# Routing, sorting and scattering half of the tokens inside the stage before, and other starts for two phases of a mixture of experts

### What is the reference?

```python
# third stage: three levels of an MLP on a normalised input
u = layernorm(x)
for lev in range(3):
    u = gelu_tanh(u @ cms_w1[lev] + cms_b1[lev]) @ cms_w2[lev] + cms_b2[lev]
x = x + u
# fourth block, on the layer norm xf of that
logits = gelu(xf @ router_w1 + router_b1) @ router_w2 + router_b2
topk_p, topk_i = top_k(softmax(logits), 2)            # 8 experts, 2 per token
integrated, v = xf, 0
for _ in range(2):                                    # two iterations
    ctx = concat([integrated, v])
    shared = step(gelu(ctx @ shared_w1 + ..) @ shared_w2 + .., integrated, v)
    routed = sum over the 2 experts of weight * step(expert(ctx), integrated, v)
    halt = sigmoid(gelu(integrated @ halt_w1 + ..) @ halt_w2 + ..)
    integrated, v = blend(integrated, v, shared, routed, halt)
out = xf + integration_weight * (gelu(integrated @ refine_w1 + ..) @ refine_w2 + ..)
```

### Which lines change?

1. On POOL, the product fbiw, the two memsets of hT and the wait for the fill of the slots with zeros stand ahead of the third stage. On every engine the stage's pairs are written out, so that single pairs can hold other work.
2. The third pair (b = 4) also routes half 0: the variance, square root and reciprocal are taken for one half at a time; DVE's `r_norm` of sequences 0 to 3 stands behind and between the operations that make the next level's input; PE's `r_turn` of sequences 0 and 1 ends the second level, that of 2 and 3 stands inside the third, and the four `r_hidden` stand between the pair's two last products; ACT's four `r_gelu` end the pair.
3. The fourth pair (b = 6) also sorts half 0: PE's four `r_logits` follow the pair's transposes, DVE's `routes_0` does the route of four sequences in merged instructions, `hots(0)` follows, and `r_ranks(0)` and `sort(0)` stand in the first level. On POOL `moved(0)` (subtractions and additions of four sequences) stands between the normalisation and the low parts of the pair, and scatter 0 stands right behind the pair. Then come `moved(1)` and scatter 1.
4. Only half 1 is routed after the stage. Scatter 1 waits for two groups fewer on DVE. Sorting scratch and xnb lie elsewhere; the load of the fifth expert group, no longer that of the first, waits for the router to have read xnb.
5. For the expert groups that start phases 2 and 3 (LATE_STARTS, 32 and 46), SP issues the three loads of f, f+1 and f+2 at step f-3, behind that step's store; PE and ACT do the transposes and hidden layers of those groups at the end of step f-1; DVE does `elements` of f-2 and f-1 at that step as well, ahead of the updates that stand there.

```diff
+RANK_BANK = (0, 7)
+ROUTED_0, ROUTED = 5, 5 + 5 * (NSEQ // 2)
...
+LATE_STARTS = (32, 46)
+def turn_steps(s):
+    held = {g for f in LATE_STARTS for g in (f, f + 1, f + 2)}
+    middle = [("H", s + 2)] if s + 2 < NG and turned_in(s + 2) and not ({s + 2} & (held - {f + 2 for f in LATE_STARTS})) else []
+    end = [("T", s + 3)] if s + 3 < NG and turned_in(s + 3) and s + 3 not in held else []
+    if s + 1 in LATE_STARTS:
+        end = [("T", s + 1), ("H", s + 1), ("T", s + 2), ("H", s + 2), ("T", s + 3)]
+    return middle, end
...
-        xnb = TEMP[:, 0:NSEQ * SEQ].rearrange("p (a j d) -> p a j d", a=NSEQ, j=TILES)
-        tr_ = cut(TEMP, 8192 + 16 * (1 + 2 * EHID) + EXPERTS * 384 + 16 * 257)
+        xnb_0 = LX[:, 2 * SEQ:6 * SEQ].rearrange("p (a j d) -> p a j d", a=HSEQ, j=TILES)
+        xnb_1 = TEMP[:, 8 * SEQ:12 * SEQ].rearrange("p (a j d) -> p a j d", a=HSEQ, j=TILES)
+        xnb = [xnb_0[:, n] for n in range(HSEQ)] + [xnb_1[:, n] for n in range(HSEQ)]
+        tr_ = cut(KEEP[:, 0:3 * NT * P], 11 * 1024)
...
-            sp.wait_ge(S["ln_rs"], 12)
+            sp.wait_ge(S["ln_rs"], 13)
...
-                if e == 0:
+                if e == 4:
+                    sp.wait_ge(S["r_y"], NSEQ)
+                    sp.wait_ge(S["r_xa"], NSEQ)
                     sp.wait_ge(S["r_tr"], NSEQ)
...
                     load_w1(s + 5)
-                    load_in(s + 5)
+                    if not any(f <= s + 5 < f + 3 for f in LATE_STARTS):
+                        load_in(s + 5)
                 if is_e(s - 2):
                     store(s - 2)
+                for f in LATE_STARTS:
+                    if s == max(f - 3, 0):
+                        for g in (f, f + 1, f + 2):
+                            load_in(g)
...
+            def moved(half):
+                for t in range(HSEQ * half, HSEQ * (half + 1)):
+                    pool.wait_ge(S["r_xn"], t + 1)
+                    pool.tensor_tensor(tiles(Y1, t), xnb[t], rows(wl("murow")), ALU.subtract).then_inc(S["r_y"], 1)
+                for t in range(HSEQ * half, HSEQ * (half + 1)):
+                    pool.tensor_tensor(tiles(X, t), tiles(X, t), xnb[t], ALU.add).then_inc(S["r_xa"], 1)
+                pool.wait_ge(S["r_y"], HSEQ * (half + 1))
+                pool.wait_ge(S["r_xa"], HSEQ * (half + 1))
...
+            def ones_row(h):
+                pool.wait_ge(S["c3_xb"], NSEQ)
+                pool.wait_ge(S["r_l"], HSEQ * (h + 1))
+                pool.memset(HS[96:97, HSEQ * h:HSEQ * (h + 1)], 1.0).then_inc(S["r_one"], 1)
+                pool.wait_ge(S["so_pos"], h + 1)
+                pool.wait_ge(S["r_one"], h + 1)
...
+                if b == NSEQ - 2:
+                    moved(0)
...
             pool.tensor_tensor(fbiw, wl("fb2row"), wl("iwrow"), ALU.mult).then_inc(S["p_set"], 1)
-            for t in range(NSEQ):
-                pool.wait_ge(S["r_xn"], t + 1)
-                pool.tensor_tensor(tiles(Y1, t), xnb[:, t], rows(wl("murow")), ALU.subtract).then_inc(S["r_y"], 1)
-            for t in range(NSEQ):
-                pool.tensor_tensor(tiles(X, t), tiles(X, t), xnb[:, t], ALU.add).then_inc(S["r_xa"], 1)
-            pool.wait_ge(S["r_y"], NSEQ)
-            pool.wait_ge(S["r_xa"], NSEQ)
+            pool.wait_ge(S["z_fill"], 16 * Z_FILLS)
+            pool.wait_ge(S["p_set"], 2)
             pool.memset(hT[EHID:P], 0.0).then_inc(S["p_set"], 1)
             pool.wait_ge(S["p_set"], 3)
             pool.memset(hT[EHID:EHID + 1], 1.0).then_inc(S["p_set"], 1)
             pool.wait_ge(S["p_set"], 4)
...
+            for b in range(0, NSEQ, 2):
+                c3(b)
+            ones_row(0)
+            for m in range(HT):
+                scatter(0, m)
+            moved(1)
+            ones_row(1)
+            for m in range(HT):
+                need(pool, S["v_el"], 3 * m // 4 - 1)
+                scatter(1, m)
...
-                    if h == 1:
-                        pool.wait_ge(S["v_el"], 1 + 3 * m // 4)
-                    scatter(h, m)
...
+            def half_variance(h):
+                part = slice(HT * h, HT * (h + 1))
+                dve.wait_ge(S["st_c"], 4 * NSEQ + HSEQ * (h + 1))
+                dve.tensor_scalar(v1[:, part], MV[:, 0, part, 1], LN_EPS, None, ALU.add).then_inc(S["ln_var"], 1)
+            def half_scale(h):
+                part = slice(HT * h, HT * (h + 1))
+                dve.wait_ge(S["ln_sd"], 11 + h)
+                dve.reciprocal(RS[:, 0, part], SD[:, part]).then_inc(S["ln_rs"], 1)
             def r_norm(t):
-                dve.wait_ge(S["ln_rs"], 12)
+                dve.wait_ge(S["ln_rs"], 12 + t // HSEQ)
...
+            def routes_0():
+                dve.wait_ge(S["r_l"], HSEQ)
+                dve.tensor_tensor(lg, PS[:, 5, 0:HT * 8].rearrange("p (j e) -> p j e", j=HT), rows(wl("rb2")[:, 0:8], HT), ALU.add)\
+                    .then_inc(S["r_v"], 1)
+                dve.wait_ge(S["r_v"], 1)
+                for j in range(HT):
+                    last = dve.max(m8[:, j], lg[:, j])
+                last.then_inc(S["r_v"], 1)
+                dve.wait_ge(S["r_v"], 2)
+                for j in range(HT):
+                    last = dve.max_index(ix[:, 8 * j:8 * j + 8], m8[:, j], lg[:, j])
+                last.then_inc(S["r_v"], 1)
+                dve.tensor_tensor(dd[:, 0:HT], m8[:, :, 0], m8[:, :, 1], ALU.subtract).then_inc(S["r_v"], 1)
+                dve.wait_ge(S["r_v"], 3)
+                dve.tensor_copy(ixf[:, 0:HT], ix.rearrange("p (j e) -> p j e", j=HT)[:, :, 0:2]).then_inc(S["r_v"], 1)
...
+            for b in range(0, NSEQ, 2):
+                routing, sorting = b == HSEQ, b == NSEQ - 2
+                if sorting:
+                    routes_0()
+                    hots(0)
+                for lev in range(LEVELS - 1):
+                    c3_low(b, lev, 0)
+                    if routing and lev == 0:
+                        half_scale(0)
+                    c3_low(b, lev, 1)
+                    if routing:
+                        r_norm(2 * lev)
+                    c3_next(b, lev, 0)
+                    c3_next(b, lev, 1)
+                    if routing:
+                        r_norm(2 * lev + 1)
+                    if sorting and lev == 0:
+                        sort(0)
+                c3_out(b, 0)
+                c3_out(b, 1)
+                if b == HSEQ - 2:
+                    half_variance(0)
+            half_variance(1)
+            half_scale(1)
+            for t in range(HSEQ, HSEQ + 3):
+                r_norm(t)
+            for t in range(HSEQ, NSEQ):
                 if t + 3 < NSEQ:
                     r_norm(t + 3)
                 r_route(t)
-                if t == HSEQ - 1:
-                    hots(0)
-                if t == HSEQ:
-                    sort(0)
             hots(1)
             sort(1)
...
-                if s >= 2:
+                if s >= 2 and s - 1 not in LATE_STARTS and s not in LATE_STARTS:
                     elements(s - 2)
+                if s + 1 in LATE_STARTS:
+                    elements(s - 1)
+                    elements(s)
...
+            def half_root(h):
+                part = slice(HT * h, HT * (h + 1))
+                act.wait_ge(S["ln_var"], 11 + h)
+                act.activation(SD[:, part], v1[:, part], ACT.Sqrt).then_inc(S["ln_sd"], 1)
+            def r_evacuate(t, part):
+                act.wait_ge(S["r_tr"], t + 1)
+                if part == 0:
+                    need(act, S["r_h"], t - 1)
+                act.activation(xTs[:, t % 2, part], PS[:, t % 2, :], ACT.Copy).then_inc(S["r_xT"], 1)
+            def r_gelu(t):
+                act.wait_ge(S["r_h"], t + 1)
+                act.activation(HS[:, t], PS[:, t if t < HSEQ else 2 + t % 2, :], ACT.Gelu, bias=wl("gb")).then_inc(S["r_g"], 1)
+            for b in range(0, NSEQ, 2):
+                c3_turned(b)
+                if b == HSEQ:
+                    half_root(0)
                 for lev in range(LEVELS):
                     for k in (0, 1):
...
-            pairs(act, c3)
-            root(11)
...
+                        if b == HSEQ and lev == LEVELS - 1:
+                            r_evacuate(2 * k, k)
+                            r_evacuate(2 * k + 1, k)
+                        c3_gelu(b, lev, k)
+                if b == HSEQ:
+                    for t in range(HSEQ):
+                        r_gelu(t)
+            half_root(1)
...
+                middle, end = turn_steps(s)
+                if s % 2 == 0 and s >= 2 and s not in LATE_STARTS:
                     soft(s // 2 - 1)
                 if s < NG:
                     gates(s, 0)
-                if s + 2 < NG and turned_in(s + 2):
-                    hidden_gelu(s + 2)
+                for what, g in middle:
+                    hidden_gelu(g)
                 if s < NG and unit_count(s) == 2:
                     gates(s, 1)
-                if s + 3 < NG and turned_in(s + 3):
-                    turned(s + 3)
```

(72 more changed lines are left out.)

237 lines of the change are left out of this document (110 added, 127 removed).

### What did one profiled run look like?

One profiled execution on the slowest core, in us unless ns is written; L12 is line 12 of the kernel. 1 busy time (PEld: TensorE's weight loads), 2 busy tenths in 40 slices (PEclk: granted clock), 3 DMA queues, 4 the chain that ended last, 5 costly groups with the idle time before them and its releaser, 6 DMA issues. The chain is left out here.

```text
span 1117.5 us, 13856 instructions
## 1 busy us (share of the span) xinstructions
PE 823.1 (74%) x3958; PEld 587.8 (53%) x3958; DVE 693.8 (62%) x1592; ACT 583.3 (52%) x1063; POOL 506.1 (45%) x438
## 2 busy tenths in 40 slices
PE   2789996587878858888897524767656887878655
PEld 1478885444444435767776413555544554555334
DVE  5623232647788776466465823879953987697734
ACT  2844443544445217565574203886756786678621
POOL 3342201334543555224022873567773677364073
PEclk9989999689899978999998766888878998899778
DMA  9900000000000000000001013536655764645122
GB/s 351 426 18 1 1 0 1 1 0 1 1 1 0 1 1 0 1 1 0 0 0 57 12 50 87 144 137 192 205 179 177 214 203 143 193 128 136 49 69 81
DMA packets 71485, 91.16 MB, mean 82 GB/s; under 512 B 18688, under 2 KB 57600, under 8 KB 69376
## 3 DMA queue, kind: packets, MB, share of 16 engines
q1 hardware_dynamic: 61040, 64.73, 18.2%
q0 software_dynamic: 10240, 25.18, 7.4%
q10 hardware_dynamic: 144, 0.52, 0.2%
HBM read 44.26 MB, written 46.14 MB: 81 GB/s over the span
## 5 line engine op out<-in xcount | busy, mean ns | idle before, releaser
L594 POOL DMA_INDIRECT KEEP<-moved,small x128 | 133.7, 1044 | 116.6 <-issue 64.6
L584 POOL DMA_INDIRECT slots<-KEEP,small x128 | 133.6, 1044 | 65.5 <-issue 35.5
L1737 PE MATMUL PS<-TEMP,KEEP 128*128 x320 | 108.5, 478 | 26.5 <-ACT TEMP L1300 26.5
L1300 ACT ACTIVATE TEMP<-PS 128x512 f32<-128x512 f32 (+2 forms) x92 | 51.3, 560 | 92.8 <-DVE TEMP L985 92.5
L1755 PE MATMUL PS<-KEEP,TEMP 128*64 128x128 f32 x480 | 67.7, 296 | 36.0 <-ACT KEEP L1327 29.6
L518 POOL TENSOR_TENSOR KEEP<-KEEP 128x1024 f32<-128x1024 f32 x32 | 61.9, 1948 | 65.4 <-PE PS L1568 63.6
L985 DVE COPY TEMP<-PS 128x256 f32<-128x256 f32 (+1 forms) x92 | 42.4, 477 | 78.5 <-PE PS L1726 57.5
L1737 PEld LDWEIGHTS PS<-TEMP,KEEP 128*128 128x128 f32 x320 | 62.5, 210 | 52.4 <-issue 37.8
L1755 PEld LDWEIGHTS PS<-KEEP,TEMP 128*64 128x64 f32 x480 | 57.1, 149 | 57.6 <-ACT KEEP L1327 34.4
L1635 PE MATMUL PS<-TEMP_R 128*128 128x512 f32 x288 | 77.4, 421 | 11.7 <-POOL TEMP_R L553 8.2
L860 DVE TENSOR_TENSOR TEMP_R<-KEEP,TEMP_R 128x512 fp32r<-128x512 f32 x64 | 62.4, 999 | 34.1 <-ACT KEEP L1260 33.7
(11 more groups left out here) (235 smaller groups left out, 1965.6 us busy)
## 6 DMA issues: line engine op xcount, KB each, us to landing
slots<-LX SPq DMA_DIRECT2D x14, 1024.0 KB, 25.0
moved<-LX SPq DMA_DIRECT2D x20, 512.0 KB
TEMP<-slots SPq DMA_DIRECT2D x20, 512.0 KB, 4.6
TEMP<-experts SPq DMA_DIRECT2D x80, 64.5 KB
TEMP<-slots SPq DMA_DIRECT2D x20, 256.0 KB, 3.3
moved<-LX SPq DMA_DIRECT2D x20, 256.0 KB
TEMP<-early SPq DMA_DIRECT2D x1, 2765.0 KB, 12.2
TEMP<-experts SPq DMA_DIRECT2D x80, 32.5 KB
```

The costliest lines, as they stand in the source:

```text
L584: pool.indirect_dma_start(dst, bass.IndirectOffsetOnAxis(ap=pos[:, h, 2 * m + k:2 * m + k + 1], axis=0), src, None).then_inc(SC[h], 16)
L594: pool.indirect_dma_start(G[:, n % 4, k, 0:w], None, src, bass.IndirectOffsetOnAxis(ap=pos[:, h, 2 * m + k:2 * m + k + 1], axis=0))\
L1300: act.activation(TG[:, g % 4, q_tiles(g, u), o:o + z - a], q_part(g, u, a, z), ACT.Tanh, scale=0.5)\
L1737: last = pe.matmul(o, hT[:, e % 3, P * j:P * (j + 1)], EW2[:, bass.ds(at[j], n)], start=True, stop=True)
```

### How long did it take before?

| what | value |
| --- | --- |
| median of three runs | 1118.17 us (1116.36 to 1121.91) |
| the profiled execution's own time | 1119.41 us |
| its span in the trace | 1117.5 us |
| granted clock of TensorE, mean share | 0.888 |
| PE busy | 823.1 us (74%) |
| PEld busy | 587.8 us (53%) |
| DVE busy | 693.8 us (62%) |
| ACT busy | 583.3 us (52%) |
| POOL busy | 506.1 us (45%) |
| instructions | 13856 |

### Faster or slower?

The edit saved 3.1% of the run time.

The changed kernel takes 1083.99 us, the median of four runs (1080.59 to 1086.36), and the kernel before 1117.30 us beside it (four runs, 1116.36 to 1121.91). The ratio is 0.969, with an interval from 0.9667 to 0.9713: some 33 us less, where 28 were forecast (1090 us, range 1070 to 1108).

A forecast was written before the change was run, and what follows sets the result against it. PE was taken to be held by scatter 0, and scatter 0 by POOL. First expert group -30.4, second scatter -1, late starts +3 sum to -28.4 from 1119.41: 1091.0, forecast 1090 us, range 1070 to 1108.

The forecast's parts named there:

- The step that carried the forecast: First expert group: scatter 0 moves into the third stage, the second sort becomes the late wait; 653.1 instead of 683.5, -30.4 us.
- The stretch behind the sort: From the second sort's last positions to the first expert transposes: 4.6 us instead of 35.32, -30.7 us.
- router and sort of the second half: Behind the third stage: four sequences routed instead of eight, 28.7 us against 46.79, positions at 648.5.
- The set-up: On POOL ahead of the stage's first normalisation: fbiw product and two memsets delay the stage by +3.2 us, 2.7 to 3.8.
- The third pair: The third stage's pair that routes: square root, r_norm, turns, evacuations and hidden products add 11.2 us, 4.1 to 17.3.
- The lower bound of the term: Low end of the third pair's added cost, given as 4.1 us in the range 4.1 to 17.3.
- The fourth pair: The third stage's last pair, which sorts: logits, route, ranks and sort add +4 us, 1.3 to 22 if nothing hides.
- The tables: ACT in the third pair: two gelu table loads, covered by its 7.05 us wait; without that cover up to 2.6 us more.
- the 7.05 us that the prediction counted on: ACT's wait in a third-stage pair for the next pair's transposes, taken to hide the four gelus and their table loads.
- The second sort: DVE behind the third stage: runs partly beside POOL's moved(1), taken at 7 us, 4.6 to 10.8.
- The last rival: Scatter 0 in third stage and router: DVE starves POOL's DMAs, 3.0 us each; slower, 1134 us; chance 0.06.
- The late starts: Groups 32 and 46: removed waits against DVE's work for two more groups ahead; +3 us in all, bounds -29 to +19.

The follow-up runs named there:

- the kernels with both edits: Changed kernel with set-up behind POOL's third-stage work and second set held until the second sort is done: 1074.42 us; the same with LATE_STARTS empty: 1077.94 us.
- the other three: Changed kernel with set-up behind POOL's third-stage work, 1081.57 us; that plus second set held until the second sort, 1074.42; both with LATE_STARTS empty, 1077.94.

### Why was the prediction right, point by point?

**What held PE.** The step that carried the forecast held: the wait of 30.68 us was scatter 0's, the scatter goes into the third stage, and the wait that is late next is the second sort. PE's 8.48 us at 642.09 end with it, and putting the scatter back behind POOL's second set brought 24 us of the gain back. The stretch behind the sort lost 29.8 us where 30.7 were worked out, and router and sort of the second half took 29.2 us where 28.7 were. That last match is in part luck: up to the sort it took 19.5 us (612.56 to 632.09) where 21.7 were put down, and the sort took 9.8 where 7 were.

**The set-up** cost 3.46 us; 3.2 were taken, all on the path, as its move shows.

**The third pair** was the term that was mis-sized: 11.2 us were taken and 6.5 measured. Part by part, hidden products cost 3.43 (555.82 to 559.25) for 4.1, turns 1.6 (544.91 to 545.70, twice) for 2.1, the square root a wait of 1.30 on PE (519.33) for 1.8, r_norm 0.7 (a wait of 1.17 at 531.54, 0.49 at the same place of the second pair) for 2.0, and the evacuations nothing for 1.2. The working priced PE's rows by their length; a row of matmuls is followed by the next before its end, so the distance between starts is the price. It charged 5.0 us for DVE and ACT, of which PE waited 2.0. The parts add up to 7.0, half a microsecond more than the pair grew. The lower bound of the term, 4.1, leaves out the 2.1 of the turns, which the list takes in full; by its own terms it is 6.2.

**The fourth pair** cost 2.9 us for 4. Logits delay the first level by 0.8: 4.37 us from transposes to it (562.82 to 567.19) against 3.54. The ranks take PE 2.0 inside the level (575.10 to 577.13). The first sort took 4.5 us as predicted, and POOL's first set was done in time: POOL then waited 11.05 us for ACT, at 565.08.

**The tables.** The Trainium skill (ScalarE: Activation LUTs, section Table sets: the hidden batching unit) has gelu and the approximated gelu in different sets, and the trace agrees: ACT loads a table at 553.15 and another at 568.21, 1.28 us each. The first lies in ACT's wait for the hidden products. The second lies behind a wait for PE, not in the 7.05 us that the prediction counted on, because its first user is the next pair's gelu; there it delays ACT's first gelu of the fourth pair. Logits and ranks make up that pair's 2.9 us by themselves, so a cost of this load is not shown.

**The second sort** was put at 7 us between bounds of 4.6 and 10.8 and took 9.8. Held apart from POOL's tensor operations, it took 4.5. The Trainium skill (SBUF — State Buffer, section SBUF: two separate sides) calls the port pair of DVE and POOL an exclusive lock, held for a whole instruction; the row of 1.24 us in place of 0.18 agrees, as POOL's four additions beside it take 1.37 each (5.46 at 635.79).

**The last rival,** a scatter starved by DVE, did not come. The first three DMAs stand 1.67, 1.59 and 1.80 us apart, while DVE makes low halves without a gap (from 589.0 to 593.9); from the fourth on they stand 1.26 apart, 40.4 us from the first to the last. Five times as long, the prediction's estimate from the Trainium skill (SBUF — State Buffer, section SBUF: two separate sides), is not seen.

**The late starts** were taken at +3 us and are worth 2 to 3.5 us the other way: the sign was wrong, the size small. Three comparisons agree on the sign, none by much. The stretch that they alter, from the first gather of phase 0 to that of phase 3, takes 294.3 us in the changed kernel and 296.5 without them, 292.3 and 298.2 in the kernels with both edits; but in the kernel before it takes 295.1, and 295.5 with them. The mechanism is the one that was described: POOL starts earlier (4.97 us of idle time in place of 17.95, or of 16.97 in the changed kernel without late starts) and then waits for the first update (9.73). The sum of both, 14.70, is less than either. The prediction had that update 1.5 us later at each start. It came 1.6 us earlier: 111.0 us behind the first gather of phase 0 (732.02 to 843.04) in place of 112.6 (730.09 to 842.73) without late starts. How much of DVE's 9.4 us for two more groups was hidden was not taken apart.

**The rest** gave back 3.2 us behind the first expert transposes, where 2 were expected, for other reasons; that the sums are near each other is luck. Phase 0 takes 84.74 us up to the first gather in place of 83.0. From there to the first gather of phase 3 it is 294.3 in place of 295.1. The tail behind that gather takes 58.1 us in place of 55.9, and there it is TensorE's clock. The busy time of the stretch from the last sequence's transposes to its second product, in the kernel before:

```profile
1103.90:1109.60 5.70, 5.70 (x29) 3.79 (x30) 3.80 (x6) 2.69 (x4) 0.00 (x0) 1.00 0.31 92
```

And in the changed kernel:

```profile
1068.60:1076.60 8.00, 8.00 (x28) 5.03 (x29) 3.81 (x6) 2.61 (x4) 0.00 (x0) 0.70 0.22 66
```

The same instructions (one record fewer in the second) stand in 5.7 us at a granted clock of 1.00, which is 2.4 GHz throughout, and in 8.0 us at 0.70, between the two levels of 1.2 and 2.4 GHz: 2.3 us more. Ahead of it PE had waited 3.59 us for DVE's updates in the one and 4.32 in the other. It is no accident of one execution: from the last gather's start to the end are 19.5 us in both profiles of the changed kernel, and also without late starts and with scatter 0 late; 17.2 in the kernel before, 17.1 there with the late starts, 17.0 with the second set held; and 18.7 in the other three. What makes the clock fall there was not tried. The 1.7 us of phase 0 were not taken apart.

### What carries over to other kernels?

Look for the stretch in which no engine computes, ask which queue it waits for, and start that queue's work earlier beside a stage that leaves its engine idle; what was moved here cost the stage mostly the distance between its starts on PE, some 7.9 of the 9.4 us that the two pairs grew. When the long wait is gone, read the one that comes next by the same view: here a single wait on POOL, which keeps its tensor operations away from DVE's sort, was worth another 4.6 us up to the first expert transposes, and 8 by the medians. Set-up work belongs in a wait that the queue has anyway, not ahead of the first instruction of a stage.

### What was not expected of the hardware?

A DVE instruction on few values took nearly as long as one POOL operation beside it: 1.24 us against 0.18. POOL's indirect DMAs were nearly untouched by DVE: 1.26 us apart beside the second router, at most 1.80 beside DVE's low halves. And the same instructions at the end of the kernel took 2.3 us more in the changed kernel, where TensorE was granted 0.70 of its clock and not 1.00. Over the changed kernel's nine runs the spans lie 6.2 us apart (1078.8 to 1085.0) at mean clocks from 0.899 to 0.908.
